# Expert loop of a routed feed-forward: slot numbers compacted with the operands exchanged, scatters ahead of the next gathers

### What is the reference?

```python
def ffn(x, Ws, bs, W1, b1, W2, b2):          # N = 4096 tokens, D = 256, E = 8 experts, F = 1024
    k = N // E                                # 512 tokens per expert
    xf = x.reshape(N, D)
    route_prob = softmax(xf @ Ws + bs).T
    route_vals, routes = top_k(route_prob, k) # each expert takes its 512 best tokens
    xin = xf[routes]
    h = gelu(einsum('ekd,edf->ekf', xin, W1) + b1[:, None, :])
    out = einsum('ekf,efd->ekd', h, W2) + b2[:, None, :]
    out = out * route_vals[..., None]
    return zeros((N, D)).at[routes.reshape(-1)].add(out.reshape(-1, D))
x = x + 0.5 * ffn(layernorm(x), ...)
x = x + attention(layernorm(x), ...)
x = x + 0.5 * ffn(layernorm(x), ...)
```

### Which lines change?

The compaction product has its operands exchanged: `mv` is stationary and `hot` moves, so the result is 20 partitions x 128 columns in another part of the same bank. VectorE copies it to memory (`flat_slots`), and TensorE transposes it back to 128 x 20 between the first and the second chunk of the down products. VectorE reads the slot numbers behind the last output of the expert. Before, it read them ahead of the operands of the next expert. GpSimd issues the scatters of e before the gathers of e + 2.

```diff
+        flat_slots = sb("flat_slots", [P, P])
 # gpsimd
                 def expert(e, r, ahead=2):
+                    scatter(e, r)
                     if ahead == 2:
                         gather(e + 2, r)
-                    scatter(e, r)
 # tensor, compact(e, r)
                     pe.wait_ge(s["slots_read"], START + e)
                     for c in range(NC):
-                        m = pe.matmul(slots[:, 0:SC * NV], hot[:, r, c, :],
+                        m = pe.matmul(slots[0:SC * NV, P:2 * P],
                                       mv[:, bass.ds(c * E + e, 1), :, :].rearrange("p o a v -> p (o a v)"),
-                                      start=(c == 0), stop=(c == NC - 1))
-                    m.then_inc(s["slots_ready"], 1)
+                                      hot[:, r, c, :], start=(c == 0), stop=(c == NC - 1))
+                    m.then_inc(s["compacted"], 1)
+
+                def turn_slots(e):
+                    pe.wait_ge(s["compact_copied"], START + e + 1)
+                    pe.transpose(slots[:, 0:P], flat_slots[:, :], ident[:, :]
+                                 ).then_inc(s["slots_ready"], 1)
 # tensor, down(e, r, ahead)
                     for c in range(SC):
+                        if c == 1 and ahead == 2:
+                            turn_slots(e + 2)
 # tensor, before the loop
-                compact(0, 0)
-                compact(1, 1)
+                for e in range(2):
+                    compact(e, e)
+                    turn_slots(e)
                 turn_gathered(0, 0, 0)
 # vector
                 def one_hot(e, r, half):
                     if half == 0:
-                        dve.wait_ge(s["slots_ready"], START + prior(e))
+                        dve.wait_ge(s["compacted"], START + prior(e))
                 def indices(e, r):
                     dve.wait_ge(s["slots_ready"], START + e + 1)
-                    dve.wait_ge(s["rows_added"], START + e - 2)
-                    seq.mark(dve.tensor_copy(idx_out[:, r, :], idx[:, r, :]))
-                    seq.mark(dve.tensor_copy(gate_out[:, r, :], gate[:, r, :]))
                     slot_numbers(e, r)
+
+                def copy_slots(e):
+                    dve.wait_ge(s["compacted"], START + e + 1)
+                    dve.tensor_copy(flat_slots[0:SC * NV, :], slots[0:SC * NV, P:2 * P]).then_inc(s["compact_copied"], 1)
 # vector, expert(e, r, ahead)
                     if ahead == 2:
-                        indices(e + 2, r)
-                    else:
-                        dve.wait_ge(s["rows_added"], START + e)
-                        seq.mark(dve.tensor_copy(idx_out[:, r, :], idx[:, r, :]))
-                        seq.step(dve.tensor_copy(gate_out[:, r, :], gate[:, r, :]))
+                        copy_slots(e + 2)
+                    dve.wait_ge(s["rows_added"], START + e)
+                    seq.mark(dve.tensor_copy(idx_out[:, r, :], idx[:, r, :]))
+                    seq.step(dve.tensor_copy(gate_out[:, r, :], gate[:, r, :]))
                     if ahead >= 1:
                         split_gathered(e + 1)
                     output(e, r, 0)
...
                     output(e, r, 2)
                     output(e, r, 3)
-
+                    if ahead == 2:
+                        indices(e + 2, r)
+                seq.step(dve.memset(flat_slots[:, :], 0.0))
                 for e in range(2):
                     one_hot(e, e, 0)
                     one_hot(e, e, 1)
+                    copy_slots(e)
                     dve.wait_ge(s["slots_ready"], START + e + 1)
                     slot_numbers(e, e)
```

More of the change, by code:

```diff
@@ L263, in ffn @@
         pe="b1_turned projected xn_turned xT_used lg_turned probs_turned total_ready t_turned eq_ranked sel_ranked "
-           "slots_ready xg_turned "
+           "compacted slots_ready xg_turned "
            "h_ready o_ready",
@@ L267, in ffn @@
             "masks_ready sel_ready hot_hi_ready mv_ready "
-            "onehot_ready idx_ready slots_read xT_hi xT_ready w1_split w2_split h_split o_used out_ready")
+            "onehot_ready idx_ready compact_copied slots_read xT_hi xT_ready w1_split w2_split h_split o_used out_ready")
     gathered = [core.pool_dma_sem("gathered") for _ in range(2)]
@@ L648, in up, with down @@
                         m.then_inc(s["h_ready"], 1)
-                def down(e, r):
+                def down(e, r, ahead=2):
                     pe.wait_ge(s["w2_split"], START + e + 1)
                     for c in range(SC):
+                        if c == 1 and ahead == 2:
+                            turn_slots(e + 2)
                         pe.wait_ge(s["o_used"], START + SC * e + max(c - 1, 0))
@@ L667, in expert @@
                         compact(e + 2, r)
-                    down(e, r)
+                    down(e, r, ahead)
                 pe.wait_ge(s["mv_ready"], START + SC // 2)
                 pe.wait_ge(s["mv_upper_ready"], START + SC // 2)
-                compact(0, 0)
-                compact(1, 1)
+                for e in range(2):
+                    compact(e, e)
+                    turn_slots(e)
                 turn_gathered(0, 0, 0)
```

### What does the profiler show before the change?

The page is one execution under the profiler, slowest core; times in us unless marked ns, Lnnn a source line. Parts: engine busy times, 40 slices in busy tenths (PEclk is TensorE's granted clock), DMA queues, the critical chain, the costliest instruction groups (busy, mean ns, idle before and its releaser), DMA issues. The chain is left out here.

```text
span 1499.6 us, 21835 instructions
## 1 busy us (share of the span) xinstructions
PE 1162.1 (77%) x7692; PEld 693.9 (46%) x7692; DVE 768.3 (51%) x1440; ACT 860.1 (57%) x1142; POOL 398.7 (27%) x419
## 2 busy tenths in 40 slices
PE   3334999993668716599999999999967622999996
PEld 2223898983334402133333333333326321889896
DVE  6577777853756440532313232231326667777763
ACT  3302546351446516499999999999971300563552
POOL 0013464633311121021212112121200005446543
PEclk9655999996789956799999999999988855899998
DMA  7700444434234859007345171643006610343532
GB/s 236 253 0 28 124 112 121 105 57 114 96 131 142 146 186 193 9 11 94 44 58 77 24 97 23 82 57 44 12 8 205 220 61 25 86 116 99 125 84 28
DMA packets 87477, 139.93 MB, mean 93 GB/s; under 512 B 9024, under 2 KB 63040, under 8 KB 84032
## 3 DMA queue, kind: packets, MB, share of 16 engines
q1 hardware_dynamic: 75104, 122.03, 34.1%
q0 software_dynamic: 12288, 16.79, 6.3%
HBM read 92.38 MB, written 46.40 MB: 93 GB/s over the span
## 5 line engine op out<-in xcount | busy, mean ns | idle before, releaser
L1285 ACT ACTIVATE probs<-psum 128x1024 f32<-128x1024 f32 (+3 forms) x640 | 509.7, 992 | 54.9 <-PE psum L1386 52.6
L1401 PE MATMUL psum<-probs,v_ones 128*32 128x512 f32 (+3 forms) x2560 | 305.5, 550 | 27.7 <-DVE yo L1517 27.1
L1386 PE MATMUL psum<-q_rows,k_rows 49*128 49x512 f32 (+3 forms) x1280 | 252.1, 450 | 23.6 <-SPq L1138 12.5
L1386 PEld LDWEIGHTS psum<-q_rows,k_rows 49*128 49x128 f32 x1280 | 115.7, 187 | 296.5 <-ACT probs L1285 266.7
L1198 POOL TENSOR_SCALAR_AFFINE_SELECT probs<-probs 128x256 f32<-128x256 f32 x256 | 102.5, 406 | 448.9 <-ACT probs L1285 445.3
L1513 DVE LOAD_MASK_SELECT den<-psum x32 | 0.4, 14 | 352.8 <-PE psum L1401 352.8
L488 ACT ACTIVATE hT<-psum,b1T 128x512 f32<-128x512 f32 x128 | 87.7, 689 | 137.5 <-PE psum L636 137.4
L634 PE MATMUL psum<-weights_upper,hT_upper 128*128 128x256 f32 x512 | 152.6, 298 | 0.6
L635 PE MATMUL psum<-weights_rest,hT_upper 128*128 128x256 f32 x512 | 151.9, 297 | 0.0
L636 PE MATMUL psum<-weights_upper,hT_rest 128*128 128x256 f32 x512 | 151.5, 296 | 0.0
L419 POOL DMA_INDIRECT xg<-xn_dram,idx x64 | 95.7, 1495 | 166.0 <-DVE idx L811 134.3
(11 more groups left out here) (183 smaller groups left out, 1646.3 us busy)
## 6 DMA issues: line engine op xcount, KB each, us to landing
weights<-in_L_ffn_W_dram SPq DMA_DIRECT2D x32, 1024.0 KB, 6.7
qk_dram<-qk_parts SPq DMA_DIRECT2D x16, 1024.0 KB, 6.6
q_rows<-qk_dram SPq DMA_DIRECT2D x48, 256.0 KB
k_rows<-qk_dram SPq DMA_DIRECT2D x48, 256.0 KB
xn_dram<-weights SPq DMA_DIRECT2D x8, 1024.0 KB, 4.5
X<-in_L_attn_x_dram SPq DMA_DIRECT2D x4, 1024.0 KB, 9.8
x_dram<-X SPq DMA_DIRECT2D x1, 4096.0 KB, 17.3
X<-x_dram SPq DMA_DIRECT2D x8, 512.0 KB, 8.7
```

Source lines behind the costliest of these rows:

```text
L1285: act.activation(pr_[:, n % RING_P, :, c0:BLK], src[:, n % RING_S, :, c0:BLK], ACT.Exp, scale=SCALE).then_inc(s["expd"], 1)
L1386: m = pe.matmul(ps[2 * (n % RING_S) + tl][:, c0:BLK], kr[rows, g % 2, pr, kt * P:(kt + 1) * P], qr[rows, g % 2, pr, q * BLK + c0:(q + 1) * ...
L1401: m = pe.matmul(ps[6 + blk % 2][32 * j:32 * j + 32, c0:BLK], va[:, b * TC + kt, (h0 + j) * VW:(h0 + j) * VW + 32], pr_[:, (n + j // 2) % R ...
```

### How long did it take before?

| what | value |
|---|---|
| time, median of 3 runs | 1497.37 us (1495.5 to 1502.1) |
| the profiled execution's own time | 1501.59 us |
| its span | 1499.6 us |
| TensorE matmul busy | 1162.1 us (77%) |
| VectorE busy | 768.3 us (51%) |
| ScalarE busy | 860.1 us (57%) |
| GpSimd busy | 398.7 us (27%) |
| mean granted TensorE clock | 0.865 |

### What was predicted before the run?

TensorE was taken to set the time in the expert loop. Stalls 38, compaction 4 and prologues 8 us make 50, less some 5: 45 us slower, 1541 us, range 1516 to 1560; slower by over 0.5% had chance 0.87.

### Did it help?

New time over old: 1.0568, so slower.

The changed kernel takes 1582.99 us (median of 4 runs, 1582.09 to 1585.62) against 1497.92 us (4 runs) for the kernel before. The ratio is 1.0568, 95% interval 1.0541 to 1.0595: 85 us slower, twice the 44 us that were forecast.

What follows compares the result with a forecast made beforehand.

Steps and rivals of the forecast that it cites:

- The stall: Expert loop: TensorE waits about 3.2 us for gathered rows issued behind the scatters' landing; 12 stalls, about 38 us.
- the upper case: Expert loop: the stall is nearer 5 us if a gather is again drawn out to 2.86 us.
- The compaction: Expert loop: 32 products stay near 2.33 us; one more copy and transpose add about 0.3 us per expert, 4 us in all.
- The prologue: Before the first up product: compaction grows from 1.01 to 3.3 us at low clock; 3 to 5 us per phase, 8 summed.
- The gain of 5 us from reading slots off VectorE's path: Expert loop: slots read off VectorE's path to the next expert's operands save some 5 us.
- The strongest argument for the other outcome: Expert loop: early scatters let gathers just make it, denser compaction keeps the clock up through down products; time near 1490 us.

### Why the kernel became slower, and which step of the prediction failed

**The main cause.** Issuing the scatters of an expert ahead of the gathers of the expert after the next puts the scatters' completion wait (GpSimd waits until the rows have landed in memory) in front of these gathers. TensorE then waits for the gathered rows once in each of twelve loop turns, about 70 us together, where the kernel before has no such wait in its loops. The order swapped alone in the kernel before gave 1592.2 us against 1499.4; the changed kernel with the completion wait moved behind the gathers gave 1522.5 us against 1583.0. The exchange of the operands (the small products that compact the slot numbers take the one-hot matrix as the moving operand) isn't the cause: with that part alone undone the kernel took 1596.0 us. Nor is the late reading of the slot numbers, which was not in the kernel that took 1592.2 us. Of the 24.5 us left with the wait moved, some 16 are shorter waits for the same gathers in the loops (up to 2.1 us each).

**The stall was foreseen, its size was not.** The prediction expected TensorE to stall because the gathers now start behind the landing of the last scatter. It took the chain from the last output to the last gathered row as 13.2 us, against 10.0 us of up products that cover it: 3.2 us of stall, 12 times, 38 us. The cover was right (10.25 us, from the last output at 271.21 us to the end of the up products at 281.46 us). The chain took 16.35 us (a landing is counted as the profile lists it, from the issue of the transfer):

| part | forecast | measured |
|---|---|---|
| last output to last scatter's issue | 0.3 us | 0.85 us |
| issue of that scatter to its landing | 6.0 us | 5.9 us |
| its landing to first gather's issue | not in the sum | 1.1 us |
| first to last gather's issue | 4.0 us | 4.42 us |
| issue of the last gather to TensorE's start | 2.9 us | 4.08 us |

A turn of the second feed-forward phase shows the same, in pieces of the chain of work that ended last (start, us, what):

```profile
1382.80 5.83 DMA out_dram<-y,idx_out
...
1389.76 0.38 POOL xg L420
...
1394.20 4.00 DMA xg<-xn_dram,idx
...
1398.25 1.97 PE psum L633 x8
```

The scatter lands at 1388.63 us and the first gather starts at 1389.76 us, 1.13 us later.

This is the step that failed: the term "about 3.2 us" per stall measured 6.1 us. The landing of the scatter was sized right. The handovers were not: 0.85 us from VectorE's last output to the scatter instead of 0.3 us, and 1.1 us between the landing and the next gather that the sum left out. The last gather's landing took 4.0 us instead of the median of 2.9 us that was used, and the four issues 0.4 us more. Why that gather landed later than the median wasn't tested. As the stall is a difference of two near numbers, an error of 3.15 us in 16, a fifth, doubled it. The prediction named 5 us as the upper case, but its range didn't reach that far: 12 times 5 us is 60 us, which with its other terms ends at 1564 us, above its own upper bound of 1560.

The Trainium skill says in "Perfetto Trace Analysis", section "DMA Instruction — SWDGE (GPSIMD)", that the profile's end of such an instruction is the end of descriptor generation and not of the data movement. By that rule the 1.56 us of a scatter's row say nothing of when its data has landed, and the trace agrees: it landed 5.9 us after its issue, and 7.00 us passed from its issue to the gather that waited for it. The Trainium skill's "DMA: Bandwidth & Descriptors", section "Anatomy of one DMA — SWDGE (gpsimd) path", puts setup and completion handling of one transfer at about 2.0 us. Here the last scatter, 128 rows of 1 KB added to memory, landed 5.9 us after its issue, and no run splits this into setup, movement and completion. The measurement decides: with 2.0 us in place of 6.0 us the forecast chain would have been 9.2 us against 10.0 us of cover, and no stall.

**The compaction was mis-sized, and its sign turned on the clock.** The prediction let the 32 products stay near 2.33 us, with 0.3 us more for copy and transpose. They took 3.51 us behind the 6.1 us stall, and 3.87 us behind a 2.0 us stall, both at a granted clock of 0.52 to 0.57. That is 110 to 121 ns each. Down products with 256 moving columns start 0.21 us apart at a granted clock of 0.50, so 128 columns at that pace would take 107 ns, an estimate. Against that, in the changed kernel the down products behind them ran wholly at 2.4 GHz. With the old compaction (20 moving columns) they started at 1.2 GHz, for 3.6 us behind the long stall, and with a granted clock of 0.88 over 13.9 us in the kernel before. So the exchange costs more in itself and got more back: with the stall in place the exchanged form is 13 us faster (1583.0 against 1596.0 us). Per turn, 3.6 us of down products at half the clock lose 1.8 us, and the exchanged products take 0.5 us more than the old ones (3.51 against 3.03 us), an estimate of about 1.3 us before the added copy and transpose. Why the clock came back sooner isn't settled: the exchange changed operands, copy and transpose at once, and no run took them apart. What the exchange does without a stall wasn't measured.

**The prologue, the work ahead of the loops, was over-sized.** The prediction had 3 to 5 us of loss in each of the two. The compaction ahead of the loops took 3.49 us instead of 1.01, close to the forecast 3.3 us. Yet the first up product came only 1.85 us later (138.77 against 136.92 us), since TensorE had stood 6.2 us for the first gather anyway and that wait shrank to 1.10 us. Two phases make about 4 us, where 8 were in the sum.

**The gain of 5 us from reading slots off VectorE's path** had no place to come from: TensorE had no idle time in the loop of the kernel before (27.35 of 27.40 us busy), so nothing that VectorE did earlier could shorten it. With the new order and the old compaction, late reading gave 1596.0 us and early reading 1592.2 us, so no gain shows there either.

With measured sizes the sum closes. From the first up product to the last scatter, the first phase grew from 213.0 to 254.1 us and the second from 213.4 to 251.7 us; with the two prologues that is 83 us, against 85 measured.

**The strongest argument for the other outcome** had the scatters, no longer queued behind gathers, landing early enough for the gathers to come in time, and the new compaction holding the clock up. The scatters of the first chunks did start as their chunks were ready, but the last one can't start before the last output, and that one sets the wait. Its second half came true in part: the clock was low in the compaction itself (0.52), but back at full when the down products began. That was worth far less than the stall.

### What carries over to other kernels?

Before moving a transfer behind another, look for the completion wait between them: it is the wait, not the order, that is dear. With the wait moved behind the gathers, but still ahead of the next scatters, the same order took 1522.5 us instead of 1583.0. And where a stall is forecast as a chain minus its cover, both near 10 to 16 us, put the error of the chain into the range: give every handover between engines and every restart behind a wait a term of its own (0.85 and 1.1 us here), and let the range reach the slow end of every landing time.

### What did the runs show of the hardware?

- The rows' durations for indirect transfers are short (1.56 us for a scatter) beside the time to their landing (5.9 us from its issue). With the gathers issued from 1.87 us behind the last scatter's issue on, that scatter still landed 5.9 us after its issue. The four gathers were then 6.20 us from first to last issue instead of 4.42 us, beside VectorE's comparisons, and TensorE started 3.4 us after the last one's issue instead of 4.08 us.
- A scatter issued while VectorE ran the large comparison that builds the one-hot matrix took 2.78 to 3.12 us on GpSimd, and 1.56 us where that comparison started 0.65 us after it. This is the kernel before with only the order changed, GpSimd's timeline; VectorE's comparison runs there from 272.68 to 274.97 us:

```profile
271.09 1.56 POOL L427 DMA_INDIRECT x_dram<-y,idx_out  x1 [0.44 <-issue]
273.28 3.12 POOL L427 DMA_INDIRECT x_dram<-y,idx_out  x1 [0.64 <-issue]
279.98 1.18 POOL L419 DMA_INDIRECT xg<-xn_dram,idx  x1 [3.57 <-issue]
```

The next gather still started 6.7 us after that scatter's issue, against 7.00 us with the short row: the landing (5.6 us after the issue here) set it, not the length of the row.
- TensorE's granted clock stood at 0.50 after 6 us of idling, and also fell for some microseconds around the compaction after only 2.0 us of idling (0.57 from 269.3 to 273.2 us), and in the kernel before with no idling at all (0.50 from 263.4 to 265 us, behind the compaction with 20 moving columns).
